# Two attention layers run as one unrolled pipeline, with the normalisation moved to the probabilities

**Profiler page.** How to read it: one execution, slowest core, us unless ns; L and a number is a source line. 1 busy time by engine, 2 the same in 40 slices (tenths; PEclk the granted TensorE clock), 3 DMA queues, 4 the chain that set the end, 5 groups by cost and what they waited for, 6 DMA issues and landing times. The chain is left out here.

```text
span 1005.2 us, 15982 instructions
## 1 busy us (share of the span) xinstructions
PE 798.6 (79%) x4702; PEld 604.2 (60%) x4705; DVE 760.4 (76%) x1563; ACT 517.2 (51%) x1327; POOL 444.5 (44%) x447
## 2 busy tenths in 40 slices
PE   6788999999799999707999924676899999970165
PEld 3467999999599999605777712223555555550133
DVE  1586777777578888496777745887799999959977
ACT  0223444445245555204666612358888878509185
POOL 1003444443445554254555347030788889813111
PEclk9779999999889999757999966787899999995577
DMA  8706100000400000102454545101332323110000
GB/s 289 253 0 259 78 1 0 0 0 1 174 1 1 0 0 0 42 0 82 145 148 146 130 132 186 42 0 40 110 105 84 105 84 105 42 42 0 1 11 32
DMA packets 30028, 72.21 MB, mean 72 GB/s; under 512 B 5506, under 2 KB 19586, under 8 KB 27474
## 3 DMA queue, kind: packets, MB, share of 16 engines
q1 hardware_dynamic: 25362, 58.92, 16.9%
q0 software_dynamic: 4608, 12.59, 5.0%
HBM read 60.94 MB, written 10.55 MB: 71 GB/s over the span
## 5 line engine op out<-in xcount | busy, mean ns | idle before, releaser
L1749 POOL TENSOR_TENSOR arena<-arena 128x1024 f32<-128x1024 f32 x63 | 147.5, 2369 | 30.8 <-DVE arena L1715 30.8
L1715 DVE TENSOR_TENSOR_SCAN arena<-arena,ps 128x1024 f32<-128x1024 f32 x64 | 143.5, 2276 | 13.6 <-PE ps L1636 8.5
L662 POOL TENSOR_TENSOR arena<-arena 128x256 f32<-128x256 f32 x64 | 46.5, 726 | 201.7 <-DVE arena L656 201.7
L1656 PE MATMUL ps<-arena 128*128 128x512 f32 x256 | 120.1, 592 | 0.0
L712 ACT ACTIVATE arena<-arena 128x128 f32<-128x128 f32 x256 | 98.9, 390 | 20.4 <-DVE arena L682 19.9
L721 ACT ACTIVATE arena<-ps 128x512 f32<-128x512 f32 x64 | 38.2, 597 | 134.4 <-PE ps L609 134.4
L589 PE MATMUL ps<-arena 128*128 (+3 forms) x768 | 97.9, 278 | 2.5 <-PEq L731 0.9
L589 PEld LDWEIGHTS ps<-arena 128*128 128x128 f32 (+1 forms) x768 | 92.4, 195 | 4.0 <-issue 2.9
L1046 POOL DMA_INDIRECT arena<-tokens,arena x64 | 62.1, 970 | 68.3 <-PE ps L1067 49.5
L1681 ACT ACTIVATE arena<-arena 128x1016 f32<-128x1016 f32 x64 | 72.5, 1135 | 22.9 <-DVE arena L1715 22.8
L1691 ACT ACTIVATE arena<-arena 128x256 f32<-128x256 f32 x192 | 81.3, 494 | 0.1
(11 more groups left out here) (314 smaller groups left out, 1712.5 us busy)
## 6 DMA issues: line engine op xcount, KB each, us to landing
arena<-c_rows SPq DMA_DIRECT2D x32, 512.0 KB, 3.6
arena<-in_E_gu SPq DMA_DIRECT2D x8, 1024.0 KB, 11.9
expert_out<-arena SPq DMA_DIRECT2D x64, 128.0 KB
arena<-in_E_dn SPq DMA_DIRECT2D x1, 4096.0 KB, 13.5
arena<-in_ctxT SPq DMA_DIRECT2D x2, 1024.0 KB, 5.0
arena<-in_X_o SPq DMA_DIRECT2D x1, 2048.0 KB, 20.1
arena<-in_A_o SPq DMA_DIRECT2D x1, 2048.0 KB, 27.8
arena<-in_F_w SPq DMA_DIRECT2D x2, 1024.0 KB
```

Source lines behind the costliest of these rows:

```text
L1656: t = eng.matmul(ps[:, 2 * k + half, :], ident, hC[s % 4][:, half * 512:(half + 1) * 512], start=False, stop=n == ST - 1)
L1715: eng.tensor_tensor_scan(hst[s % 4], dA[s % 4], psD[s % 2].rearrange("p k m -> p (k m)"), 0.0, ALU.mult, ALU.add).then_inc(h_ready, 1)
L1749: eng.tensor_tensor(hC[s % 4], hst[s % 4], Csb[i % 4], ALU.mult).then_inc(hC_ready, 1)
```

**Old kernel.**

- median of 3 runs: 1001.19 us (999.14 to 1003.2)
- profiled execution: time, span: 1006.94 us, 1005.2 us
- busy share of the span: TensorE 79%, VectorE 76%, ScalarE 51%, GpSimd 44%
- A's first queries start: 83.65 us
- X's first queries start: 261.88 us
- X's last output product starts: 408.42 us
- routing block's first instruction (GpSimd): 422.67 us
- GpSimd, one add or multiply on 128x256 or 64x256 fp32: 0.72 to 0.73 us, three in each slot
- VectorE, the normalisation of a slot's values, 128x256: 0.43 us
- ScalarE, one exponent of a slot, 128x128: 0.39 us, four in each slot

**Reference program.**

```python
x = x + attn(layernorm(x))                        # A: causal, 16 heads
x = x + xattn(layernorm(x), ctx, token_ids)       # X: window mask per token, 16 heads, query latent of 96
x = x + moe(layernorm(x))                         # logits = h @ gate_w.T + gate_b; top_k(logits, 4)
...
# in each attention
attn = softmax(scores * scale + mask)             # normalised over the keys
out = einsum('bhqk,bkhd->bqhd', attn, v).reshape(B, S, H * V_HEAD) @ out_proj_w
```

**Change tried.**

- A and X become one block without a hardware loop. 12 slots of A run alone, then 20 of A and 20 of X alternate, then 12 of X run alone; each engine's order is written out over 64 slots.
- VectorE's normalisation of the values goes. GpSimd multiplies the probabilities (128 x 512) by the inverse sums before they are transposed. The probabilities have three buffers in place of two.
- The values product is turned round: the latents (128 x 64) are the stationary operand, 256 columns of transposed probabilities move, once for the even heads into PSUM partitions 0 to 63 and once for the odd ones into 64 to 127. The result is what the turn by TensorE gave before, so the turn goes.
- Residual, LayerNorm, transposes of its result, and latents or logits are done batch by batch, some slots behind the batch's last slot. The top 8 of the logits are taken there too, from a copy in SBUF, one batch at a time.
- The load of the experts' down weights, which overwrites A's weights, starts behind A's last output product, in place of behind the end of A's block.

```diff
-        un = view(o, 512, "p (d h r) -> p d h r", d=2, h=GH); o += 512
...
+        ALONE = 12
+        order = [("A", s) for s in range(ALONE)]
+        for s in range(ALONE, NB * NG):
+            order += [("A", s), ("X", s - ALONE)]
+        order += [("X", s) for s in range(NB * NG - ALONE, NB * NG)]
+        SLOTS_A = len(order)
+        slots = [(name, s // NG, s % NG) for name, s in order]
+        last_of = {(name, b): i for i, (name, b, g) in enumerate(slots) if g == NG - 1}
+        ends = sorted(last_of, key=last_of.get)
+        end_no = {key: n for n, key in enumerate(ends)}
+        LAG = {"A": 7, "X": 8}
+        turn_at = {last_of[key] + LAG[key[0]]: key for key in ends}
+        after_at = {last_of[key] + LAG[key[0]] + 1: key for key in ends}
+        SPAN = max(after_at) + 2
...
+        pr = view(o, 1536, "p (d h t) -> p d h t", d=3, h=GH); o += 1536
+        prT = view(o, 1024, "p (d a e t) -> p d a e t", d=2, a=2, e=2); o += 1024
...
-                    t = eng.transpose(ps[:, psV, j * P:(j + 1) * P],
-                                      un[:, d, 2 * j:2 * j + 2].rearrange("p h r -> p (h r)"), ident)
...
-                eng.tensor_tensor(un[:, d], ps[:, psU, 0:GH * R].rearrange("p (h r) -> p h r", h=GH),
-                                  rinv[:, d].unsqueeze(2).to_broadcast([P, GH, R]), ALU.mult).then_inc(un_ready, 1)
...
+        BANK_O = {"A": 7, "X": 6}
+        SCALE = {"A": float(P) ** -0.5, "X": float(VH + R) ** -0.5}
...
+            def _(eng):
+                for e in range(0, E, 8):
+                    for c in range(DC):
+                        load(eng, "wgu", wgu[:, c, e:e + 8], a["E_gu"][:, c, e:e + 8])
+                down_sent = False
+                for b in range(NB):
+                    if not down_sent and last_of["X", b] > last_of["A", NB - 1]:
+                        eng.wait_ge(o_done, last_of["A", NB - 1] + 1)
+                        load(eng, "wdn", wdn, a["E_dn"])
+                        load(eng, "bias", bias_gu, a["E_bias"])
+                        load(eng, "bias_dn", bias_dn, a["E_bias_dn"])
+                        down_sent = True
+                    eng.wait_ge(h_ready, end_no["X", b] + 1)
+                    eng.dma_start(hd[b * P:(b + 1) * P], h[:, b]).then_inc(tokens_out, 16)
+
...
+                def queries(i):
+                    name, b, g = slots[i]
+                    L = layer[name]
+                    src = hT if name == "A" else L["qc"].unsqueeze(1)
+                    if i >= 2:
+                        eng.wait_ge(q_scaled, i - 1)
+                    if name == "X" and g == 0:
+                        eng.wait_ge(small_ready, end_no["A", b] + 1)
...
+                def turn_probs(i):
+                    eng.wait_ge(pr_ready, i + 1)
+                    if i >= 1:
+                        eng.wait_ge(prT_ready, i)
+                    for j in range(GH):
+                        t = eng.transpose(ps[:, 4, j * P:(j + 1) * P], pr[:, i % 3, j, :], ident)
+                    t.then_inc(prT_done, 1)
+
+                def values(i):
+                    name, b, g = slots[i]
+                    eng.wait_ge(prT_ready, i + 1)
+                    if i >= 1:
+                        eng.wait_ge(uT_ready, i)
+                    for e in range(2):
+                        t = eng.matmul(ps[e * R:(e + 1) * R, 5, 0:2 * P], layer[name]["kvn"][:, b, :], prT[:, i % 2, :, e, :],
+                                       start=True, stop=True)
+                    t.then_inc(u_done, 1)
...
+                def turn_norm(name, b, i):
+                    eng.wait_ge(h_ready, end_no[name, b] + 1)
+                    if i >= 0:
+                        eng.wait_ge(prT_ready, i + 1)
+                    if end_no[name, b]:
+                        eng.wait_ge(small_ready, end_no[name, b])
+                    for c in range(DC):
+                        t = eng.transpose(ps[:, 4, c * P:(c + 1) * P], h[:, b, c * P:(c + 1) * P], ident)
+                    t.then_inc(hT_done, 1)
+
+                def after_norm(name, b, i):
+                    eng.wait_ge(hT_ready, end_no[name, b] + 1)
+                    if i >= 0:
+                        eng.wait_ge(prT_ready, i + 1)
+                    if name == "A":
+                        for c in range(DC):
+                            t = eng.matmul(ps[0:QC, 4, 0:P], LX["wdq"][:, c, :], hT[:, c, b * P:(b + 1) * P],
+                                           start=c == 0, stop=c == DC - 1)
+                    else:
+                        for c in range(DC):
+                            eng.matmul(ps[:, 4, 0:E], hT[:, c, b * P:(b + 1) * P], gate_w[:, c, :], start=c == 0, stop=False)
+                        t = eng.matmul(ps[:, 4, 0:E], ones[0:1, :], gate_b[0:1, :], start=False, stop=True)
+                    t.then_inc(small_done, 1)
+
+                for t in range(SPAN):
+                    if 0 <= t - 6 < SLOTS_A:
+                        output(t - 6)
+                    if 0 <= t - 5 < SLOTS_A:
+                        values(t - 5)
+                    if 0 <= t - 2 < SLOTS_A:
+                        scores(t - 2)
+                    turned = min(t - 5, SLOTS_A - 1)
+                    if t in turn_at:
+                        turn_norm(*turn_at[t], turned)
+                    if t in after_at:
+                        after_norm(*after_at[t], turned)
+                    if t < SLOTS_A:
+                        queries(t)
+                    if 0 <= t - 4 < SLOTS_A:
+                        if t in turn_at:
+                            eng.wait_ge(hT_ready, end_no[turn_at[t]] + 1)
+                        if t in after_at:
+                            eng.wait_ge(small_ready, end_no[after_at[t]] + 1)
+                        turn_probs(t - 4)
+
+            @block.vector
+            def _(eng):
+                def rope(i):
...
+                def inverse(i):
+                    eng.wait_ge(exp_done, i + 1)
+                    if i >= 3:
+                        eng.wait_ge(pr_ready, i - 2)
+                    eng.reciprocal(rinv[:, i % 3], rsum[:, i % 3]).then_inc(rinv_ready, 1)
+
+                def residual(name, b):
+                    n = end_no[name, b]
+                    eng.wait_ge(o_done, last_of[name, b] + 1)
+                    eng.tensor_tensor(x[:, b], x[:, b], ps[:, BANK_O[name], 0:D], ALU.add).then_inc(res_ready, 1)
+                    eng.wait_ge(res_ready, n + 1)
+                    eng.bn_stats(stats[:, b, :], x[:, b, :]).then_inc(stats_in, 1)
+                    eng.wait_ge(stats_in, n + 1)
+                    eng.bn_aggr(mv[:, b, :], stats[:, b, :]).then_inc(var_ready, 1)
+
+                def normed(name, b):
+                    n = end_no[name, b]
+                    eng.wait_ge(rstd_ready, n + 1)
+                    eng.wait_ge(var_ready, n + 1)
+                    eng.tensor_scalar(h[:, b, :], x[:, b, :], mv[:, b, 0:1], rstd[:, b:b + 1], ALU.subtract,
+                                      ALU.mult).then_inc(h_ready, 1)
+
+                def best(b):
+                    eng.wait_ge(small_ready, end_no["X", b] + 1)
+                    eng.max(top[:, b], logit[:, b]).then_inc(top_ready, 1)
+                    eng.wait_ge(top_ready, b + 1)
+                    eng.max_index(topi[:, b], top[:, b], logit[:, b]).then_inc(topi_ready, 1)
+
+                for t in range(SPAN + 1):
+                    if 0 <= t - 1 < SLOTS_A:
+                        rope(t - 1)
+                    if t + 1 in turn_at:
+                        residual(*turn_at[t + 1])
+                    if t in turn_at:
+                        normed(*turn_at[t])
+                    if t - 1 in after_at and after_at[t - 1][0] == "X":
+                        best(after_at[t - 1][1])
+                    if 0 <= t - 2 < SLOTS_A:
+                        softmax(t - 2)
+                    if 0 <= t - 3 < SLOTS_A:
+                        inverse(t - 3)
...
+                def probs(i):
+                    eng.wait_ge(prT_done, i + 1)
+                    if i >= 2:
+                        eng.wait_ge(u_done, i - 1)
+                    eng.activation(prT[:, i % 2].rearrange("p a e t -> p (a e t)"), ps[:, 4, :],
+                                   ACT.Copy).then_inc(prT_ready, 1)
+
+                def mixed(i):
+                    eng.wait_ge(u_done, i + 1)
+                    if i >= 2:
+                        eng.wait_ge(o_done, i - 1)
+                    eng.activation(uT[:, i % 2], ps[:, 5, 0:2 * P].rearrange("p (a s) -> p a s", a=2),
+                                   ACT.Copy).then_inc(uT_ready, 1)
+
+                for t in range(SPAN + 1):
+                    if 0 <= t - 5 < SLOTS_A:
+                        probs(t - 5)
+                    if 0 <= t - 3 < SLOTS_A:
+                        exponents(t - 3)
+                    if t in turn_at:
+                        name, b = turn_at[t]
+                        eng.wait_ge(hT_done, end_no[name, b] + 1)
```

(170 more changed lines are left out.)

244 lines of the change are left out of this document (14 added, 230 removed).

**Estimate beforehand.** TensorE was taken to bound the kernel: 286 + 10 + 5 + 21 = 322 us for the attention section, plus 2 us for VectorE, 324 us, 15 less than 339, and perhaps 3 more from overlap; forecast 983 us, range 968 to 996.

**Outcome.** New time over old: 0.973, so faster.

The changed kernel takes 974.04 us (median of 4 runs, 973.44 to 975.89) against 1001.78 us before (999.14 to 1003.2): a ratio of 0.973, 95% interval 0.970 to 0.975, or 28 us. The profiled spans are 971.7 and 1005.2 us. They stand 6 us further apart than the medians: the profiled execution of the kernel before, at 1006.94 us, was 5 us above its median, and the times outside the changed part differ too (the first queries start at 83.65 us before and at 80.34 us here).

A forecast was written before the change was run, and what follows sets the result against it.

The forecast's parts named there:

- What bounds it: Both attention layers: TensorE bounds the kernel, busy 124.5 of 125 us in the first and all of 100 us in the second.
- The slot's saving: Values product on TensorE: 0.87 us against 0.84 us before, the 0.22 us turn gone; 0.2 us x 64 = 12 us.
- Norms inside, waits, fill and drain: Attention stretch outside the slots: norm transposes, latents and logits 10 us, waits 5 us, one fill 7 us, one drain 14 us.
- The 128x512 multiply: GpSimd's multiply of the probabilities: near 1.3 us, taking GpSimd from 2.4 us a slot to about 3.7.
- The waits of VectorE behind GpSimd: VectorE's small steps beside GpSimd's work: up to 0.5 us a slot, VectorE at 3.7 to 4.2 us; 2 us added.
- The strongest case against: GpSimd's multiply takes twice the estimate, 5.2 us sets every slot, kernel ends near 1016 us; chance of slower 0.06.
- The merge itself: Joining both layers' pipelines: one fill of 7 us and one drain of 14 us remain; perhaps 3 us more from edge overlap.

**Why the prediction was right in direction and range, and too small in size.**

The main cause of the gain is the form of the values product. Its two halves write different halves of the PSUM partitions and overlap on TensorE, and the turn behind them goes. This takes 0.35 us off each of 64 slots (a slot is one batch and four heads of one layer) in a stretch in which TensorE sets the pace. With the new product alone, in the old arrangement of two blocks, the attention stretch fell from 339.0 to 314.9 us, and the whole change measured 314.7. With both halves in the same PSUM partitions the same merged kernel had 341.9 us, and was 0.4% slower than the kernel before.

**What bounds it: right.** The prediction had TensorE set each slot, and it does, before and after: in the changed kernel it is busy for all of 160 us in mid-stretch, at full clock.

**The slot's saving: the step that missed.** The prediction priced the new values product by the output product, four records with 256 moving columns in 0.87 us, and so foresaw a saving of 0.2 us a slot, 12 us. The four records take 0.58 us, as they start in pairs. Put in the same PSUM partitions they start one by one and take 1.01 us: the overlap is worth 0.43 us a slot, 27 us over the kernel. TensorEngine Tiling (Array Packing) in the Trainium skill says under Key Properties that tiles of the array work independently, loads and matmuls alike. TensorE: Matmul & The Clock Gate in the Trainium skill says in Part 3, under What picks the tile position, that the PSUM partition at which an output starts sets its column tile. The trace agrees with both, 0.58 against 1.01 us.

Some of this is given back, at a price that the prediction did not have. The output product before the values lasts 0.09 us longer and the scores behind them 0.06 us, since the 64-column weights, and the full-width ones behind them, are not loaded ahead: the loads' row has 0.33 us of idle before the 64-column weights and 0.39 us before the full-width ones behind. The profile names ScalarE's copy of the probabilities for the 0.33 us, but the same 0.33 us stood where that copy had ended 2 us before the loads. The same section of TensorEngine Tiling (Array Packing) in the Trainium skill says that a change of tiling mode drains TensorE; the trace fits that, with idle time on both sides of the 64-column loads. The net is 0.35 us a slot or 22 us, 10 us more than predicted, and that is the miss: 983 us forecast, 974.0 measured. That the time still fell inside the range of 968 to 996 us owes something to luck: without these 0.15 us a slot, which it did not foresee, the kernel would by this estimate have taken 10 us less, some 964 us.

**Norms inside, waits, fill and drain: the sum nearly right, its parts not.** The prediction had 36 us for what is not slots; it was 38.5. Norms with latents or logits cost 0.7 us a batch of A and 1.0 us of X, 13 us and not 10. Fill and drain, put at 21 us, have some 17 left. Waits were put at 5 us, and 8.5 us sat in three places at the end, where X runs alone: its next batch needs the one PSUM bank from which VectorE has not yet taken the last batch's result. At the first of them TensorE stood idle for 1.8 us, and for the next 4 us had a granted clock of 0.62, between its two levels; at the third the clock stayed at 1.00 after as long a wait. With another bank for those batches the stretch was 306.2 us and the kernel 968.1 us.

**GpSimd: right in kind, dearer in the estimate than in fact.** The 128x512 multiply was put at 1.3 us and took 1.04. GpSimd, busy for 121 of 160 us in mid-stretch, holds nothing up there. The waits of VectorE behind GpSimd were put at up to 0.5 us a slot; the mean of the small tensor_scalar went from 0.19 to 0.22 us.

**The strongest case against** needed a multiply of twice the estimate, and nothing of it came: the multiply was cheaper than estimated. Its sum was also too high by its own terms: 2.4 us and twice 1.3 make 5.0 us a slot and not 5.2, which with 21 us of fill and drain gives 341 us for the stretch and some 1003 us for the kernel, not 1016.

**The merge itself** was to save some 5 us in fills and drains and 3 us at its edges. In the attention stretch it gave nothing: two blocks with the new product had 314.9 us, one merged block 314.7. One fill and one drain did go, and the three waits for the bank took as much back: without them the merged block has 306.2 us. Nor does alternation do anything: all of A and then all of X, with the residual one slot earlier so that the waits are gone, ran at the same 4.76 and 3.87 us a slot, and had 307.4 us. The top 8 inside saves 1.7 us of the routing block, 34.5 against 32.8 us. By whole times the merge is worth more, 974.04 against 983.33 us or 0.973 against 0.984 of before; what lies outside the stretch and the routing block, 7 to 9 us, stays open.

**What to carry to other kernels.**

When a product has 64 stationary columns, give its two halves different halves of the PSUM partitions: here they overlapped, and without that the change gained nothing. Price a new form of product by a run of that form, not by the nearest row with as many moving columns. And where a merged pipeline reuses one PSUM bank for successive results, look at the phases in which one stream runs alone: a wait that the other stream covers elsewhere comes to light there, and can cost clock as well. And before you believe the engine that a profile names for a wait, look for a place where that engine was done early.

**What the runs showed of the hardware.**

- Four fp32 records of 128 rows by 64 columns with 256 moving columns took 0.58 us with the two products in different halves of the PSUM partitions, and 1.01 us in the same half; four of 128 by 128 took 0.87 us.
- At a change to weights of 64 columns and back the weights were not loaded ahead: 0.33 us of idle in the weight loads before the 64-column ones and 0.39 us before the full-width ones behind, none before 96-column ones. It cost 0.09 us more on the product ahead of the values and 0.06 us on the one behind.
- A row of TensorE that reads 160.00 of 160 us busy hid a wait of 0.09 us in every slot. The weight loads' own row showed it.
- A VectorE scan of 128x288 in the routing block took 0.75 us before and 4.40 us after. In both a GpSimd select on 96x4096 bf16 had begun beside it, 0.02 and 0.06 us earlier; that select took 4.39 us before and 3.85 us after. Two blocks with the new values product had the short scan, every merged kernel the long one. Why the two share differently stays open; the block as a whole was still 1.7 us shorter.
